# Down products with the weights stationary over 512 tokens, and gates multiplied into the activations

## The diff under test

In the expert stage the down product holds the weights stationary and streams 512 tokens of activations, so its result has channels on the partitions; shared part and all eight experts accumulate in one PSUM bank. The gate is multiplied into the activations of each expert (`scale`) before the product. For that the gates are transposed, written to memory and read back broadcast to 128 partitions, 2 MB for each chunk (`store_comb`, `spread_comb`). The sum plus x1 is transposed back by four TensorE transposes, and VectorE instead of GpSimd computes the last norm. `LAG` goes from 5 to 6. The copies of attention output (`gather_attn`) and of x1 (`keep`) on GpSimd are gone: attention writes into a layout that the transposes read directly, and x1 transposed is written where it stays. The loops that were rolled are unrolled.

```diff
             if from_exp:
...
-            dst = comb_all[:, bass.ds(batch, 1), c].rearrange("p o t e -> p (o t) e")
-            dve.tensor_tensor(dst, sm[:], hm[:], ALU.add).then_inc(comb_out, 1)
-
-        def gather_attn(pool, batch, c):
-
-            for g in range(HEADS // GROUP):
-                src = attn_all[:, bass.ds(batch * 2 + g // 2, 1), g % 2, c].rearrange("p o t c -> p (o t) c")
-                ins = pool.tensor_copy(a_t[:, :, g * GROUP * D:(g + 1) * GROUP * D], src)
-            ins.then_inc(a_ready, 1)
+            dve.tensor_tensor(comb[:].rearrange("p e t -> p t e"), sm[:], hm[:], ALU.add).then_inc(comb_made, 1)
+            dve.wait_ge(comb_made, n + 1)
+            wait(dve, comb_stored[n % CH], 16 * CT * (n // CH))
+            dve.transpose(comb_T[:, n % CH], comb[:].rearrange("p e t -> p (e t)")).then_inc(comb_out, 1)
+
+        def store_comb(sp, n):
+
+            sp.wait_ge(comb_out, n + 1)
+            for k in range(CT):
+                sp.dma_start(comb_rows[n, :, 32 * k:32 * (k + 1)],
+                             comb_T[32 * k:32 * (k + 1), n % CH]).then_inc(comb_stored[n % CH], 16)
...
-        def keep(pool, n, batch, c):
...
+        def comb_of(n, e):
+
+            if n % CH == 0:
+                return wide[:, e * NC:(e + 1) * NC]
+            return narrow[e // HALF_E][:, e % HALF_E * NC:(e % HALF_E + 1) * NC]
+
+        def spread_comb(sp, n):
+
+            u, b = n % CH, n // CH
+            sp.wait_ge(comb_stored[u], 16 * CT * (b + 1))
+            row = comb_rows[n].rearrange("j i -> (j i)")
+            if u == 0:
+                sp.dma_start(wide[:, 0:E * NC], row.partition_broadcast(P)).then_inc(comb_in[u], 16)
+            else:
+                for i in range(2):
+                    sp.dma_start(narrow[i][:, 0:HALF_E * NC],
+                                 row[i * HALF_E * NC:(i + 1) * HALF_E * NC].partition_broadcast(P)).then_inc(comb_in[u], 16)
...
-            LAG = 2 * SB + 1
+            LAG = 6
             H_BANKS = (1, 2, 3, 4)
-            Y_BANKS = (5, 6, 7)
+            Y_BANKS = (5, 6)
+            OUT_BANK = 7
...
+                def fall(u, n):
+
+                    y = psum[:, Y_BANKS[u % 2]]
                     if n == 0:
-                        pe.wait_ge(gated_out, count(it, CH * SB, SB * (u + 1)))
+                        wait(pe, summed, u - 1)
+                        pe.wait_ge(gated_out, SB * (u + 1))
+                        for s in range(SB):
+                            mm = pe.matmul(y, s2[:, s], gated[:, s], start=(s == 0), stop=False)
                     else:
-                        pe.wait_ge(gelu_out, count(it, CH * E, E * u + n))
-                    y = banks(Y_BANKS[n % 3])
+                        pe.wait_ge(scaled, E * u + n)
+                        mm = pe.matmul(y, e2[:, n - 1], act_h[:, (n - 1) % 4], start=False, stop=(n == E))
+                    mm.then_inc(down, 1)
+
+                def turn_sum(u):
+
+                    pe.wait_ge(summed, u + 1)
+                    wait(pe, normed, u)
                     for t in range(CT):
-                        tok = slice(t * P, (t + 1) * P)
-                        if n:
-                            mm = pe.matmul(y[:, t], act_h[:, (n - 1) % 4, tok], e2[:, n - 1], start=True, stop=True)
-                        else:
-                            for s in range(SB):
-                                mm = pe.matmul(y[:, t], gated[:, s, tok], s2[:, s], start=(s == 0), stop=(s == SB - 1))
-                    mm.then_inc(down, 1)
...
+                        mm = pe.transpose(psum[:, OUT_BANK, t * P:(t + 1) * P], u2T[:, t * P:(t + 1) * P], ident[:])
+                    mm.then_inc(sum_tr, 1)
...
+                        if n >= LAG:
+                            fall(u, n - LAG)
+                        elif u and n < DOWNS + LAG - UPS:
+                            fall(u - 1, n + UPS - LAG)
+                        if u and n == LAG - 1:
+                            turn_sum(u - 1)
...
-                def add_expert(it, u, n):
...
+                def add_x1(u):
+
+                    dve.wait_ge(down, DOWNS * (u + 1))
+                    wait(dve, sum_tr, u)
+                    dve.tensor_tensor(u2T[:], psum[:, Y_BANKS[u % 2]], x1T(u), ALU.add).then_inc(summed, 1)
+
+                def scale(u, e):
+
+                    dve.wait_ge(gelu_out, E * u + e + 1)
+                    if e % HALF_E == 0:
+                        dve.wait_ge(comb_in[u % CH], 16 * (u // 2 + 1) if u % CH == 0 else 32 * (u // 2 + 1))
+                    dve.tensor_tensor(act_h[:, e % 4], act_h[:, e % 4], comb_of(u, e), ALU.mult).then_inc(scaled, 1)
...
+                for u in range(CHUNKS):
+                    m = EARLY + u
+                    for s in range(SB):
...
+                        dve.tensor_tensor(gated[:, s], psum[:, H_BANKS[(2 * s + 1) % 4]], silu[:, s % 2],
+                                          ALU.mult).then_inc(gated_out, 1)
+                        if u < CH and s == 0:
+                            take_attn(dve, m, 0)
+                        if u and s == 0:
+                            for e in range(UPS - LAG, E):
+                                scale(u - 1, e)
+                            add_x1(u - 1)
+                    if u < CH:
+                        first_sum(dve, fronts, m, u, 0)
+                    for e in range(UPS - LAG):
+                        scale(u, e)
+                        if u < CH and e == 1:
+                            first_norm(dve, m)
+                        if u and e == 1:
+                            last_statistics(u - 1)
+                        if u < CH and e == 3:
+                            take_x1T(dve, m, 0)
+                        if u and e == 3:
+                            last_norm(u - 1)
+                    if u < CH:
+                        gates(dve, fronts, m, False)
```

More of the change, by code:

```diff
@@ L176, in seq_postln_moe_kernel @@
         x1T_out = sem("x1T_out")
-        kept = sem("kept")
+        comb_made = sem("comb_made")
+        comb_stored = [sem(f"comb_stored{i}") for i in range(CH)]
+        comb_in = [sem(f"comb_in{i}") for i in range(CH)]
         logits = sem("logits")
@@ L530, in router @@
             for t in tiles:
-                mm = pe.matmul(psum[:, bank, t * E:(t + 1) * E], turned[:, t * P:(t + 1) * P], rw[:],
+                mm = pe.matmul(psum[:, bank, t * E:(t + 1) * E], x1T(n)[:, t * P:(t + 1) * P], rw[:],
                                start=True, stop=True)
@@ L577, in take_x1T, with gates @@
             dve.wait_ge(x1_tr, n + 1)
-            dve.tensor_copy(turned[:], psum[:, bank]).then_inc(x1T_out, 1)
-        def gates(dve, chain, n, c, batch, from_exp):
-            dve.wait_ge(kept, n + 1)
+            dve.tensor_copy(x1T(n), psum[:, bank]).then_inc(x1T_out, 1)
+        def gates(dve, chain, n, from_exp):
             dve.wait_ge(sig_out, n + 1)
@@ L704, in body @@
                             store_parts(sp, b + 1, 1)
+                        if h == 0 and b > 1:
+                            store_comb(sp, (b - 2) * CH + 1)
+                        if h == 1 and not first:
+                            store_comb(sp, (b - 1) * CH)
                         if first and h == 0:
@@ L711, in body @@
                                 sp.dma_start(dst, src).then_inc(weights_in, 16)
-                rounds(sp, B, body)
+                        if last and h == 0:
+                            sp.wait_ge(q_stored, 16 * PRODUCTS * B)
+                            sp.wait_ge(k_stored, 16 * PRODUCTS * B)
+                            spread_comb(sp, 0)
+                unrolled(B, body)
             @block.gpsimd
@@ L877, in front @@
                         if c == 1:
-                            gates(dve, chain, n - 1, 0, b - 1, True)
+                            gates(dve, chain, n - 1, True)
                         take_attn(dve, n, bank)
@@ L914, in body @@
                     if not first:
-                        gates(dve, chain, (b - 1) * CH + 1, 1, b - 1, True)
+                        gates(dve, chain, (b - 1) * CH + 1, True)
                         assert chain.k == FRONT_STEPS
@@ L937, in seq_postln_moe_kernel @@
             gelu_out = sem("gelu_out", ctx)
+            scaled = sem("scaled", ctx)
             down = sem("down", ctx)
-            added = sem("added", ctx)
+            summed = sem("summed", ctx)
+            sum_tr = sem("sum_tr", ctx)
             t_step = sem("t_step", ctx)
@@ L951, in banks @@
                 return psum[:, i].rearrange("p (t c) -> p t c", t=CT)
-            def kept_x1T(it, u):
-                return qk_all[:, bass.ds(it, 1), 1, u * NC:(u + 1) * NC].rearrange("p o n -> p (o n)")
             @block.sync
             def _(sp):
[L959 to L966, removed]
+                store_comb(sp, EARLY - 1)
@@ new lines, in _ @@
+                spread_comb(sp, 1)
+                for n in range(CHUNKS):
+                    if n in (2, 3):
```

(195 more changed lines are left out.)

72 lines of the change are left out of this document (18 added, 54 removed).

## The program it belongs to

```python
x = layernorm(x + attention(x))
# experts, on xf = x as 8192 x 128
shared_out = silu(xf @ sw1) * (xf @ sw3) @ sw2           # hidden 256
s = sigmoid(xf @ router_w.T)                             # 8 experts
_, topk_idx = top_k(s + router_bias, 2)
s_sel = take_along_axis(s, topk_idx, axis=1)
gates = s_sel / s_sel.sum(axis=1)                        # (guarded against 0)
comb = einsum('nke,nk->ne', one_hot(topk_idx), gates)    # 8192 x 8, two non-zero a row
h = gelu(einsum('nd,edh->neh', xf, ew1))                 # hidden 128 of each expert
y = einsum('neh,ehd->ned', h, ew2)
x = layernorm(x + shared_out + einsum('ned,ne->nd', y, comb))
```

## The kernel as it stood

| what | value |
|---|---|
| runs, median (lowest to highest) | 1385.07 us (1382.42 to 1385.27) |
| the profiled execution: its time, its span | 1383.07 us, 1381.4 us |
| TensorE busy, share of the span | 1287.3 us, 93% |
| ScalarE busy | 1120.8 us, 81% |
| VectorE busy | 519.8 us, 38% |
| GpSimd busy | 177.4 us, 13% |
| busy from 85 to 1000 us (915 us): TensorE, ScalarE | 904.96 us, 911.23 us |
| first up product of the expert stage starts | 1039.05 us |
| VectorE, one silu or gated operation on 128x512 | 0.69 us |
| VectorE, gates of one chunk, 1067.28 to 1071.47 us | 4.2 us |
| GpSimd, one operation of the last norm, 128x128 | 0.80 us |
| ScalarE, one Gelu on 128x512; a table load | 0.60 us; 1.28 us |

### Profiler output for the unedited kernel

The page is one execution under the profiler, slowest core; times in us unless marked ns, Lnnn a source line. Parts: engine busy times, 40 slices in busy tenths (PEclk is TensorE's granted clock), DMA queues, the critical chain, the costliest instruction groups (busy, mean ns, idle before and its releaser), DMA issues. The chain is left out here.

```text
span 1381.4 us, 23224 instructions
## 1 busy us (share of the span) xinstructions
PE 1287.3 (93%) x8860; PEld 599.8 (43%) x8860; DVE 519.8 (38%) x1629; ACT 1120.8 (81%) x1305; POOL 177.4 (13%) x286
## 2 busy tenths in 40 slices
PE   7789999999999999999999999999987789999996
PEld 4423223333333333333333333333326678878885
DVE  4402013222232321323232232221325677787776
ACT  4569999999999999999999999999973344454442
POOL 0000010011001001100100110010002222333223
PEclk9989999999999999999999999999998899999998
DMA  6515212311410311231040113101100000000000
GB/s 206 157 33 164 59 39 67 87 35 47 130 39 28 113 41 36 73 107 35 28 126 28 57 52 107 35 28 35 35 1 1 8 8 17 16 16 15 10 16 24
DMA packets 38797, 74.58 MB, mean 54 GB/s; under 512 B 4000, under 2 KB 23328, under 8 KB 38688
## 3 DMA queue, kind: packets, MB, share of 16 engines
q1 hardware_dynamic: 37536, 68.90, 16.6%
q10 hardware_dynamic: 1152, 4.19, 0.9%
HBM read 39.53 MB, written 33.55 MB: 53 GB/s over the span
## 5 line engine op out<-in xcount | busy, mean ns | idle before, releaser
L864 ACT ACTIVATE p_sb<-psum 128x1024 f32<-128x1024 f32 x1024 | 940.7, 1087 | 17.8 <-PE psum L774 17.8
L790 PE MATMUL psum<-p_sb,v_w 128*32 128x512 f32 x4096 | 545.5, 605 | 0.7 <-ACT p_sb L864 0.7
L774 PE MATMUL psum<-q_sb,k_sb 32*128 32x512 f32 x2048 | 373.8, 495 | 11.3 <-ACT p_sb L864 11.3
L774 PEld LDWEIGHTS psum<-q_sb,k_sb 32*128 32x128 f32 x2048 | 159.8, 181 | 390.3 <-ACT p_sb L864 351.2
L1096 ACT ACTIVATE act_h<-psum 128x512 f32<-128x512 f32 x128 | 75.1, 597 | 148.3 <-PE psum L1019 147.8
L894 DVE COPY o_sb<-psum 128x512 f32<-128x512 f32 x64 | 44.3, 692 | 362.4 <-PE psum L790 362.4
L1120 DVE SCALAR_TENSOR_TENSOR acc<-psum,comb,acc 128x128 f32<-128x128 f32 x512 | 143.9, 344 | 29.8 <-PE psum L1042 27.7
L1042 PEld LDWEIGHTS psum<-e,act_h 128*128 128x128 f32 x1024 | 134.9, 194 | 11.6 <-DVE acc L1120 2.2
L1042 PE MATMUL psum<-e,act_h 128*128 128x128 f32 x1024 | 137.3, 278 | 0.0
L790 PEld LDWEIGHTS psum<-p_sb,v_w 128*32 128x32 f32 x4096 | 80.6, 108 | 126.4 <-issue 122.6
L897 DVE RECIPROCAL r_sb<-psum 128x16 f32<-128x16 f32 x64 | 16.5, 258 | 223.0 <-PE psum L798 223.0
(11 more groups left out here) (102 smaller groups left out, 845.6 us busy)
## 6 DMA issues: line engine op xcount, KB each, us to landing
q_sb<-q_rows SPq DMA_DIRECT2D x32, 512.0 KB, 3.8
q_rows<-parts SPq DMA_DIRECT2D x24, 512.0 KB, 5.0
k_rows<-parts SPq DMA_DIRECT2D x24, 512.0 KB, 4.9
k_sb<-k_rows SPq DMA_DIRECT2D x128, 96.0 KB
x_sb<-in_xT ACTq DMA_DIRECT2D x8, 512.0 KB, 5.0
q_rows<-bound SPq DMA_DIRECT2D x8, 512.0 KB, 4.2
x_t<-in_x SPq DMA_DIRECT2D x16, 256.0 KB, 3.7
result<-o_t SPq DMA_DIRECT2D x16, 256.0 KB, 2.3
```

The source lines that it names most:

```text
L774: mm = pe.matmul(psum[:, 2 * slot(p) + hh], k_sb[rows, u, t * P:(t + 1) * P].bitcast(F32R), q_sb[rows, u, c * NC:(c + 1) * NC].bitcast(F32 ...
L790: mm = pe.matmul(psum[32 * j:32 * j + 32, 6 + o % 2], v_w[:, u, t, j, :], p_sb[:, s % EXP_SLOTS, j, :], start=(t == 0), stop=(t == NT - 1))
L864: act.activation(p_sb[:, s % EXP_SLOTS, 2 * pair:2 * pair + 2, :], psum[:, 2 * slot(p):2 * slot(p) + 2, :], ACT.Exp).then_inc(exps, 1)
```

## Timing with the edit

The kernel now needs 1.1% more time.

The changed kernel takes 1399.98 us, median of four runs (1399.85 to 1401.04), against 1385.00 us before: ratio 1.0114, 95% interval 1.0097 to 1.0132. It is slower by 15 us. The profiled execution has a span of 1398.2 us against 1381.4.

What follows compares the result with a forecast made beforehand. The prediction took attention as bound by ScalarE's exponentials and the expert stage by TensorE. Terms of +5, +3.3 and +1.2 us, less about 1.3 at the end, were summed to +8 us: 1393 us, range 1381 to 1403.

Steps and rivals of the forecast that it cites:

- Attention is left alone: Attention stage: bound by ScalarE's exponentials, which the change leaves alone; no effect expected there.
- The new down products cost the same, the transposes 0.44 us: Expert stage, TensorE: ten down products cost the same as before; four added transposes of the sum cost 0.44 us a chunk.
- A wait at the start of the chunk stays, 1.7 us: Chunk start: TensorE waits an estimated 1.7 us for the seventh expert's scaling, behind silu and the first gated product on VectorE.
- So +0.4 us a chunk, +5 us: Expert stage: net +0.4 us a chunk in 13 chunks, +5 us in all.
- the forecast of a slower kernel: Whole kernel: slower, with chance 0.70, against faster 0.17 and same 0.13.
- The gates in the first two chunks, +3.3 and +1.2 us: First two chunks: 4.2 us of gate operations delay the seventh expert's product, +3.3 us in one, +1.2 us in the next.
- The end saves 1.3 us: Kernel end: last norm as four short VectorE operations instead of four GpSimd ones at 0.80 us saves about 1.3 us.
- The broadcasts of the gates cause no wait: Expert stage: broadcast gates, 2 MB a chunk with over 20 us to arrive, cause no wait.
- The other side, 1370 us: Rival, each chunk: VectorE's relief removes the wait, 1.6 us less against 0.44 more, ending at 1370 us; chance of faster 0.17.

## Afterwards

### Why the prediction was right in its direction and short in its size

The main cause of the 15 us is a new wait, not the new products. The change moved the last norm from GpSimd to VectorE, but the norm's factor for each token, `rstd`, is still computed by GpSimd, in order behind `xl`, the low part of the next chunk's activations. VectorE stands 3.69 us for it in each chunk, the multiplications of two experts' activations by their gates (the scalings) stand behind it, and TensorE, which bounds the stage, stops 1.02 us. With only the computation of `rstd` put ahead of `xl`, the chunk of 512 tokens fell from 20.20 to 19.17 us, near the 19.05 us of the kernel before, and the span from 1398.2 to 1384.9 us (median of seven runs 1388.14 us, ratio to the kernel before 1.0034 in place of 1.0114).

Point by point:

- **Attention is left alone.** Right: TensorE 904.96 us busy from 85 to 1000 us before, 904.95 after.
- **The new down products cost the same, the transposes 0.44 us.** Right for the transposes, but the ten products cost 0.36 us less than before. With both stops taken away the chunk is 17.37 us with no idle time, so that is TensorE's work. Before, the same sum was 17.28 us: the shared product 1.71 us where nothing held it up (1046.63 to 1048.34; behind a stop it takes 1.78), eight pairs of an up and an expert's product from 1206.59 to 1219.30, 12.71 us, and four more up products, 2.86 us. Inside: a pair takes 1.55 us in place of 1.59, which is 0.28 us in eight, and the shared product, with the slower matmul behind it, 0.08 us less; the transposes take 0.35 us, and the matmul behind them, 0.31 us to the next in place of 0.23, brings it to 0.43. So the work rose by 0.09 us a chunk and not by 0.44. The Trainium skill's FP8 and Floating Point Precision, TensorE Precision Notes, says that a true fp32 product makes four passes; an estimate from that for 512 columns, with one column a cycle of 2.4 GHz assumed, is 0.85 us. In a pair the trace shows about 0.86 (1.55 less 0.69 for the up product) at a granted clock of 1.00. The Trainium skill's Perfetto Trace Analysis, Matmuls, says that larger matmuls are the more efficient ones. The trace agrees, but by 0.04 us for an expert, as four products of 128 tokens already ran at nearly this pace.
- **A wait at the start of the chunk stays, 1.7 us, because the seventh expert's scaling stands behind silu and gated, the two operations of the shared part.** Right: 1.61 us by starts, and 1.70 us less a chunk when the scalings were put ahead of silu. It took the place of a wait of the same size before: 19.05 less 17.28, 1.77 us, against 19.17 less 17.37, 1.80 us.
- **So +0.4 us a chunk, +5 us.** This is the step that failed: 1.15 us a chunk, +14.9 us. The sum had one wait of TensorE where there are two. The move of the norm to VectorE was counted only for what it saves at the end, and not for the order on GpSimd in front of it. Of the 1.15 us, the wait for `rstd` is 1.03 us by the run that removed it, the work 0.09 us, and the rest the 0.03 us between the two waits at the start. So the forecast of a slower kernel was partly luck: with the wait that was missed taken out, the 13 steps cost 0.12 us each, 1.6 us, and not the 5 us of the forecast.
- **The gates in the first two chunks, +3.3 and +1.2 us, as the seventh expert's product now waits behind them.** The cause is right, with stops of 5.65 and 5.48 us ahead of that product; the sizes, +3.2 and +1.8 us, came near by a balance that the forecast did not have. With the scalings put ahead of the gates the two steps took 31.23 and 26.66 us, in place of 34.91 and 32.92: their place behind the gates costs 3.7 and 6.3 us. Without it the two steps are 0.5 and 4.5 us shorter than before (31.70 and 31.13). In the second of them TensorE's idle stretches sum to 5.7 us in place of 9.2, and its granted clock is 0.94 in place of 0.89. The clock was in no term: behind the stop of 5.48 us it was at its lower level, 1.2 GHz, and the first products there took 4.06 us in place of 2.01.
- **The end saves 1.3 us.** From the last up product's end, 1367.81 us before (1367.42 and 0.39) and 1386.27 after (1385.88 and 0.39), to the end of the span it is 13.6 and 11.9 us: 1.7 us saved. The norm alone saves that and a little more, four operations in 1.37 us on VectorE in place of 3.13 on GpSimd; against it, the way from the last up product to the norm's statistics grew from 4.48 to 4.91 us, as one more expert's product stands behind it.
- **The broadcasts of the gates cause no wait.** Right: without them from chunk 2 on the chunk takes 20.21 us, with them 20.20.
- **The other side, 1370 us, if VectorE's relief took the chunk's wait away.** The relief was real, 32.03 to 22.76 us in 40, and took nothing away, since the waits were set by order. With the order mended on both engines the kernel takes 1363.75 us (ratio 0.9861, 0.9844 to 0.9877), with the first chunks still as slow as in the changed kernel. What made it faster is the order and not the new products: TensorE's work is 17.37 us a chunk against 17.28, and the kernel before had its own wait of 1.77 us, which no run took away.

The wait for `rstd` could be read from the code of the two kernels beforehand. The Trainium skill's Perfetto Trace Analysis, Tensor Engine Instruction, calls the queues of VectorE, ScalarE and GpSimd strictly first in, first out. The trace agrees: VectorE's two scalings did not pass the norm that waited 3.69 us, and on GpSimd the power that gives `rstd` did not pass `xl`, for which the engine stood 17.97 us.

### What to carry to other kernels

When an operation moves to another engine, follow the whole chain of its operands, and ask behind which waiting instruction each link stands: an engine that is busy 4.5 us in 40 can still deliver late, because its next instruction waits for something else. Here 9 us in 40 less work on VectorE, which had slack, saved nothing; the time fell only when the instructions that TensorE waits for were put ahead of those that it does not. Compare the pace from chunk to chunk at one fixed instruction, take away each wait alone and then all, and see whether work and waits add up: here 17.37 us of work, stops of 1.02 and 1.61 us and 0.10 us for the slower product behind each make the 20.20 us of a chunk. Look at the granted clock behind long stops too, as a stop can cost more than its idle time.

### What the runs showed of the hardware

A scaling, a VectorE operation with two inputs in the on-chip buffer, takes 0.69 us alone, and GpSimd's `xl`, also with two such inputs, 1.27 us. From the changed kernel, VectorE and GpSimd:

```profile
1219.12 0.69 DVE L1124 TENSOR_TENSOR act_h<-act_h,q_sb 128x512 f32<-128x512 f32 x1 [0.56 <-ACT act_h L1100]
...
1221.24 1.27 POOL L998 TENSOR_TENSOR xl<-qk_all,xh 128x512 fp32r<-128x512 f32 x1 [17.97 <-ACT xh L1084]
```

With the power put ahead of `xl`, `xl` ran beside two scalings. The one that had started before it kept 0.68 us, the one that started within it took 1.15 us, and `xl` itself 1.59 us:

```profile
1196.68 0.68 DVE L1126 TENSOR_TENSOR act_h<-act_h,parts 128x512 f32<-128x512 f32 x1
1197.90 1.15 DVE L1126 TENSOR_TENSOR act_h<-act_h,parts 128x512 f32<-128x512 f32 x1 [0.54 <-ACT act_h L1102]
...
1196.91 1.59 POOL L998 TENSOR_TENSOR xl<-qk_all,xh 128x512 fp32r<-128x512 f32 x1 [1.81 <-ACT xh L1086]
```

It cost that kernel nothing that shows: its one stop of TensorE stands elsewhere. The Trainium skill's GPSIMD Engine Reference, in its table of specifications, says that the two engines share their interfaces to the buffer and contend when VectorE reads two inputs from it. These rows agree.

Broadcasts of 2 MB to 128 partitions landed in a median of 7.0 us, and with 119 GB/s of traffic in all or with 14 TensorE kept the same pace, 20.20 and 20.21 us a chunk.
